# A depthwise convolution and a Swin block on 8 cores: two taps moved ahead of the two softmax maxima on VectorE, and a copy ahead of a residual

### What is the reference?

```python
k = kernel * mask                               # centre tap is zero
x = depthwise_conv3x3(x, k) + x

y = roll(layernorm(x, w1, b1), (-3, -3))
q, k, v = split_heads(windows(y) @ qkv_w.T)     # 64 windows of 49 tokens per image
attn = softmax(q @ k.T * scale + bias + mask)
out = roll(unwindow((attn @ v) @ proj_w.T + proj_b), (3, 3))
x = x + out
z = layernorm(x, w2, b2)
return x + gelu(z @ fc1_w.T + fc1_b) @ fc2_w.T + fc2_b
```

### What was edited?

In the part of VectorE's step list that is used for all steps but a few of the first ones, four operations move. tap_0 and tap_1 of the next strip stood behind maxima_0 and maxima_1, one each; now both stand ahead of the two maxima. copy_v_odd, which stood behind residual_1, now stands ahead of it. No operation is added, removed or changed, no semaphore is different, and the other engines' lists stay as they are. The steps written out by hand at the start (strips 2 and 3 of the convolution) keep their order.

```diff
                 on(tap_6, t - 2)
                 on(add_table, t - 4)
                 on(tap_7, t - 2)
+                on(tap_0, t - 1)
+                on(tap_1, t - 1)
                 on(maxima_0, t - 4)
-                on(tap_0, t - 1)
                 on(maxima_1, t - 4)
-                on(tap_1, t - 1)
+                on(copy_v_odd, t - 3)
                 on(residual_1, t - 5)
-                on(copy_v_odd, t - 3)
                 on(sums_0, t - 4)
                 on(tap_2, t - 1)
                 on(tap_3, t - 1)
```

### What does the profiler show before the change?

The page is one execution under the profiler, slowest core; times in us unless marked ns, Lnnn a source line. Parts: engine busy times, 40 slices in busy tenths (PEclk is TensorE's granted clock), DMA queues, the critical chain, the costliest instruction groups (busy, mean ns, idle before and its releaser), DMA issues.

```text
span 507.1 us, 15863 instructions; the slowest of 8 cores (505.3 to 507.1 us)
## 1 busy us (share of the span) xinstructions
PE 480.4 (95%) x6888; PEld 356.6 (70%) x6888; DVE 463.1 (91%) x715; ACT 457.0 (90%) x750; POOL 312.3 (62%) x208
## 2 busy tenths in 40 slices
PE   7767899999999999999999999999999999999886
PEld 6555677777777777777777777777777777777653
DVE  7899999999999999999999999999999999986621
ACT  3335999999999999999999999999999999999974
POOL 4136677767766676667766676667666676665530
PEclk9695999999999999999999999999999999999999
DMA  4300010111110010111110110111110110000000
GB/s 102 107 24 23 2 44 23 39 40 40 39 40 24 32 44 22 40 40 38 40 38 22 36 44 22 38 40 40 39 40 19 38 43 2 19 19 17 17 17 33
DMA packets 10500, 17.54 MB, mean 35 GB/s; under 512 B 1803, under 2 KB 6078, under 8 KB 10430
## 3 DMA queue, kind: packets, MB, share of 16 engines
q1 hardware_dynamic: 10430, 16.52, 11.0%
HBM read 10.01 MB, written 6.43 MB: 32 GB/s over the span
## 4 chain that ended last, share of the span: by engine, by line
PE 58%; DVE 18%; ACT 14%; POOL 4%; issue 4%; DMA 0%; POOLq 0%; DVEq 0%; ACTq 0%
PE ps_all L927 5%; DVE acc L662 5%; ACT L540 5%; PE ps_all L975 5%; PE ps_all L981 4%; PE ps_all L893 4%; ACT prob_t L491 3%; PE ps_all L906 3%; PE ps_all L902 3%; PE ps_all L1029 3%; PE ps_all L985 3%; PE ps_all L989 3%; PE ps_all L1040 3%; ACT prob_t L485 3%; PE ps_all L1033 3%
## 5 line engine op out<-in xcount | busy, mean ns | idle before, releaser
L662 DVE SCALAR_TENSOR_TENSOR acc<-x_in,columns_sb,acc 128x392 f32<-128x392 f32 (+1 forms) x192 | 134.7, 702 | 1.5
L362 POOL TENSOR_TENSOR prob<-soft,inv_den 128x784 f32<-128x784 f32 x32 | 56.7, 1771 | 75.6 <-DVE inv_den L748 75.6
L346 POOL TENSOR_TENSOR y_r<-y,y_r 128x392 fp32r<-128x392 f32 x32 | 33.4, 1045 | 74.7 <-ACT y_r L448 74.7
L893 PEld LDWEIGHTS ps_all<-late_sb,prob 113*128 113x128 f32 x512 | 53.5, 144 | 19.8 <-issue 6.6
L893 PE MATMUL ps_all<-late_sb,prob 113*128 113x113 f32 x512 | 63.4, 268 | 3.1 <-POOL prob L367 1.8
L367 POOL TENSOR_TENSOR prob<-soft,inv_den 128x784 f32<-128x784 f32 x32 | 55.4, 1730 | 13.8 <-DVE inv_den L758 13.8
L350 POOL TENSOR_TENSOR soft<-soft,neg_max 128x784 f32<-128x784 f32 x32 | 57.9, 1809 | 4.3 <-DVE neg_max L732 4.1
L727 DVE TENSOR_TENSOR soft<-ps_all,table 128x1568 f32<-128x1568 f32 x32 | 57.3, 1790 | 1.9 <-PE ps_all L883 1.8
L355 POOL TENSOR_TENSOR soft<-soft,neg_max 128x784 f32<-128x784 f32 x32 | 57.8, 1807 | 0.0
L372 POOL TENSOR_TENSOR z_r<-z,z_r 128x392 fp32r<-128x392 f32 x32 | 42.3, 1322 | 10.6 <-ACT z_r L513 10.6
L543 ACT ACT_TABLE_LOAD x32 | 41.1, 1283 | 0.6
(11 more groups left out here) (147 smaller groups left out, 1329.6 us busy)
## 6 DMA issues: line engine op xcount, KB each, us to landing
x_in<-in_x SPq DMA_DIRECT2D x28, 261.0 KB, 2.8
out_y<-y_out SPq DMA_DIRECT2D x32, 196.0 KB, 1.9
x_in<-in_x SPq DMA_DIRECT2D x4, 319.0 KB, 2.9
late_sb<-in_late SPq DMA_DIRECT2D x1, 640.0 KB, 5.8
qkv_centre_sb<-in_qkv_centre SPq DMA_DIRECT2D x1, 256.0 KB, 4.7
wmask<-in_win_mask SPq DMA_DIRECT2D x1, 196.0 KB, 5.9
bias_q<-rel_rows SPq DMA_DIRECT2D x7, 10.7 KB
bias_q<-bias_q SPq DMA_DIRECT2D x1, 75.0 KB
```

Of the source, the lines that this page charges most:

```text
L362: pool.tensor_tensor(prob[:, n % 2, 0 * ROWS_H:1 * ROWS_H, 0:N], half_of_soft(n, 0), per_row(inv_den, 0), ALU.mult).then_inc(prob_ready[0], 1)
L662: return dve.scalar_tensor_tensor(out=sums, in0=src(dy, dx), scalar=scale, in1=sums, op0=ALU.mult, op1=ALU.add)
L893: ins = pe.transpose(to[:, p * 128:p * 128 + QUERIES], prob[0:QUERIES, n % 2, m:m + 2, :].rearrange("q e k -> q (e k)"), ident[0:QUERIES, ...
```

### How long did it take before?

| | us |
|---|---|
| median of 3 runs (508.52 to 508.98) | 508.75 |
| profiled execution, its own time | 508.88 |
| its span, slowest core (all cores 505.3 to 507.1) | 507.1 |
| busy: TensorE matmul (PE) | 480.4 (95%) |
| busy: VectorE (DVE) | 463.1 (91%) |
| busy: ScalarE (ACT) | 457.0 (90%) |
| busy: GpSimd (POOL) | 312.3 (62%) |
| chain that ended last, by engine | PE 58%, DVE 18%, ACT 14%, POOL 4%, issue 4% |
| maxima_0 and maxima_1, mean of one | 0.96 |

### What happened to the run time?

Slower: a run takes 3.6% more time than it did.

The change made the kernel slower: 527.13 us (527.11 to 527.27) against 508.87 us for the kernel before in the same rounds, a ratio of 1.0362 (95% interval 1.0349 to 1.0375), or 18.3 us. The span of the slowest core grew from 507.1 to 525.3 us.

What follows compares the result with a forecast made beforehand. The prediction took the loop through TensorE and ScalarE to bound the kernel, at 14.25 us a strip. A 0.7 us slip in about every second strip, 28 x 0.35 = 10 us, gave 518.5 us against 508.5, range 508 to 529.

Steps and rivals of the forecast that it cites:

- the wrong loop: Chain of waits: the loop runs through TensorE and ScalarE, 14.25 us a strip; VectorE matters through maxima releasing GpSimd's subtractions, then exponentials.
- the prediction's 20 us: Whole kernel: the loss if the exponentials slipped by 0.7 us in every strip, about 20 us.
- Tap 1 waits for GpSimd's low half of y: VectorE, new order: tap 1 mostly loses to GpSimd's operation at 263.73 and ends at 264.76 + 0.43 = 265.19.
- Tap 0 of an early strip: VectorE, kernel before: tap 0 took 0.62 us with GpSimd idle, but 1.18 in the steady strip.
- The exponentials slip by 0.5 and 0.7 us and drive the period: ScalarE: shifts end near 267.9 and 269.7, exponentials slip about 0.5 and 0.7 us, with no idle time to absorb it.
- The residual's delay runs beside the same slip: VectorE: moving the residual behind the odd values delays x1 by about 0.7 us, beside the exponentials' slip.
- Every second strip recovers: Tap 1 against GpSimd: a later ScalarE lets tap 1 win some strips; slip in about every second, 28 x 0.35 = 10 us.
- VectorE gains nothing: VectorE: tap 0's saving is spent in tap 1's wait.

### Why was the prediction right in direction and named the wrong loop?

The prediction said slower, 518.5 us (508 to 529), and the kernel took 527.13 us. That the time fell near the upper end of the range is in part luck: that end is about where the prediction's 20 us would lead, for exponentials that slip by 0.7 us in every strip, and the residual, on another way, happens to lose the same 0.7 us a strip.

**Main cause.** The copy of the odd values went ahead of the first residual, and the residual's output x1 is what TensorE's second centring product waits for. In the kernel before, x1 was ready at 267.56, 6.81 us after the table add's start at 260.75:

```profile
260.75 1.79 DVE L727 TENSOR_TENSOR soft<-ps_all,table 128x1568 f32<-128x1568 f32 x1
...
266.93 0.63 DVE L765 SCALAR_TENSOR_TENSOR x<-ps_all,b_proj,x 128x392 f32<-128x392 f32 x1
```

TensorE came to it only after the q and k products; in the chain of waits its two matmuls ran from 267.97 to 268.62:

```profile
267.97 0.66 PE ps_all L985 x2
268.62 0.66 PE ps_all L902 x2
```

When TensorE stands waiting for x1, they end 0.97 us after x1 (277.98 to 278.95 in the kernel after), which would have been 268.53. So the real slack was 0.09 us, not the 0.41 us between 267.56 and 267.97. The copy takes 0.69 us with 0.04 of issue. With the copy alone moved and the taps left between the maxima, x1 came 7.62 us after the table add, TensorE needed 7.35 us from there to the scores that the next table add reads, and the strip took 14.97 us instead of 14.25: 527.75 us, as much as the full change. With the two taps alone moved the kernel took 516.39 us.

**Tap 1 waits for GpSimd's low half of y: right.** It was put at 0.43 us after that operation's end and came there, 274.84 against 274.41 + 0.43, and tap 0 fell from 1.18 to 0.62 us, so that the two taps together cost VectorE nearly what they did before (2.04 us against 2.16). This agrees with the Trainium skill, "SBUF — State Buffer", section "Who interferes with whom", which says that a VectorE instruction with two SBUF inputs contends with a GpSimd instruction that reads SBUF, and that their shared ports are an exclusive lock for which issue order decides who blocks. The residual, with one input in PSUM, and the second maximum, a reduction, kept their lengths under running GpSimd work (0.63 and 0.95 us). This too agrees with that section of the Trainium skill, by which a VectorE instruction with at most one SBUF input, outside the 2-port modes, doesn't contend with GpSimd. The wait is needed for the loss: with GpSimd's operation cut to 8 columns the full change took 509.11 us. With the same cut and the copy alone moved, tap 1 still waited 0.35 us behind GpSimd's first subtraction of the maximum, and the kernel took 513.71 us.

One reading was too simple. Tap 0 of an early strip of the kernel before, 0.62 us from 33.93, was taken for a tap with GpSimd idle. GpSimd was idle only when it started; its subtraction of the maximum began 0.16 us later, at 34.09. It is a tap that came first, and it kept its length.

**The exponentials slip by 0.5 and 0.7 us and drive the period: wrong.** The first shift, GpSimd's subtraction of the maximum, got shorter itself, 1.50 us in place of 1.82, as no tap held up by GpSimd ended in it any more, so the first exponential came 6.94 us after the table add against 6.66, 0.28 late in place of 0.5. The second did not wait for its shift at all; it stood behind a square that waited for TensorE. With the taps alone moved, where this path does set the pace, it was worth 14.43 - 14.25 = 0.18 us in a steady strip, and the kernel took 516.39 us. With the taps alone moved and GpSimd's low half of y cut to 8 columns, tap 1 took 0.63 us and the kernel 507.99, so it was tap 1's wait that made them late.

**The residual's delay runs beside the same slip: the step that failed.** It was sized about right, 0.7 us (0.78 measured), but taken as hidden. The slack that it had to pass and the loop that it closes were never worked out. The chain of waits of the kernel before shows 0.41 us between x1 and its reader, and TensorE's timeline, which starts that reader at 267.80, only 0.24. Both are less than the 0.7 us added, so a wait of at least 0.3 us a strip, about 8 us as an estimate, could be read from them. TensorE's way back from a waited-for x1 to the next scores, 7.35 us, is seen only in kernels that wait: it is 7.35 us in the kernel after, 7.35 with the copy alone moved, and 7.36 with the copy alone moved and the low half of y cut. With it the loop of the kernel before was 6.81 + 7.35 = 14.16 us of a period of 14.25. In the kernel after VectorE's stretch grew by 0.78 us, to 7.59, and 7.59 + 7.35 = 14.94 us is the time of a strip. What tests this sum is the two runs for which it was worked out before they were made: 14.88 us expected and 14.97 measured with the copy alone moved, 14.40 expected and 14.40 measured with the copy moved and the low half cut.

**Every second strip recovers: wrong.** The halving from about 20 to 10 us rested on ScalarE falling behind VectorE, so that tap 1 would come first. ScalarE didn't fall behind: the table add and ScalarE's copy of the transposed probabilities are both released by TensorE, so the low half of y started 2.98 us after the table add both before and after the change (260.75 to 263.73, 270.39 to 273.37), and tap 1, 3.03 us after it, came second in every steady strip. The strip grew from 14.25 to 14.94 us, and 18.3 us over these 0.69 us is 26 to 27 strips, nearly all of the steady ones.

**VectorE gains nothing: right.** Its busy time went from 463.1 to 461.3 us.

### What carries over to other kernels?

When an operation moves on a full engine, take each operation that it passes and ask who waits for its output, then add up the loop through that reader back to the same engine; here the reader had 0.41 us to spare at most, and 0.7 us couldn't be hidden there. Waits that cost nothing where they are and a move can together exceed the slack: with the taps' waits in place the copy's move cost some 19 us, with one of them gone 4.9, with both gone next to nothing (509.11 us). So a cost must be tried with the other one taken out. An operation with two SBUF inputs on VectorE is best placed where no GpSimd operation starts just ahead of it: here one that started 0.05 us behind GpSimd took 1.42 us, and one that started 0.16 us ahead of GpSimd took 0.62. Where between these two the race turns, no run shows.

### What did the hardware show that was not expected?

A wait costs TensorE more than the idle time that shows: the two centring matmuls ended 0.97 us after x1 when TensorE was idle for it, while behind other matmuls they took 0.66 us by the chain of waits. They don't start late, as they began 0.04 us after x1. But they then took 0.93 us, where TensorE's timeline has 0.82 in the kernel before, and there their first 0.17 us (from 267.80) lie beside the end of the product ahead of them (267.97). These 0.31 us turned a visible slack of 0.41 us into 0.09.

A tap that is held up costs GpSimd too. The shift (the subtraction of the maximum) took 1.82 us where a tap that had been held up ran in its first 0.4 us, and 1.50 us with no such tap near it. This goes with the taps' place in every kernel measured: 1.81 to 1.95 us in the strips with the taps between the maxima, with or without the cut, and 1.50 with both ahead of them. In the kernel before itself the last three strips, in which no taps are left, have the shorter one:

```profile
464.98 1.51 POOL L350 TENSOR_TENSOR soft<-soft,neg_max 128x784 f32<-128x784 f32 x1
```

The low half of y took 1.04 us although the next tap was waiting from its first 0.05 us: GpSimd, which came first, lost nothing there.
